# Half of each image's mix computed two images later, inside the first projection, with the block's result kept in the output array

### Which function is being tuned?

```python
def _L0_conv_ref(x, ...):                       # layer 0
    residual = x
    h = einsum('bchw,oc->bohw', x, pw1_w) + pw1_b          # first projection
    gap = h.mean(axis=(2, 3))
    scores = sigmoid(relu(gap @ fc1_w.T + fc1_b) @ fc2_w.T + fc2_b)
    mask = top_k(scores, k)                                # k = 128 channels
    h = relu(h)
    offsets = tanh(h.mean(axis=(2, 3)) @ off_w.T + off_b)
    sel = (h * mask)[:, :k]
    outs = [dw_conv(sel, base * (1 + sigmoid(offsets[i, 0])) + tanh(offsets[i, 1]))
            for i, base in enumerate([dw3, dw5, dw7])]     # depthwise 3x3, 5x5, 7x7
    out = einsum('bchw,oc->bohw', concatenate(outs, axis=1), pw_w) + pw_b
    return out + residual                                  # "the block's result", y

def _forward(y, w_in, w_out):                   # layer 1
    x_proj = einsum('bchw,mc->bmhw', y, w_in)              # 16 maps
    f = fftshift(fft2(x_proj, norm='ortho'))
    hist = segment_sum(abs(f).mean(axis=1) * high_mask, angle_bins)   # 180 bins
    peak_angles = two_peaks(smooth(hist))
    gain = where(near(peak_angles) & high_mask, 1.2, where(high_mask, 0.8, 1.0))
    x_enh = ifft2(ifftshift(f * gain)).real
    return y + einsum('bmhw,cm->bchw', x_enh, w_out)       # the mix
```

### Which lines change?

Stage C of images 1 to 6 now mixes only chunks 0 to 15 of the image before, one after every eight channels. Chunks 16 to 31 of image n-2 are mixed in stage A of image n (images 2 to 7): after every even chunk of the projection, one product into PSUM banks 6 and 7 and one addition into `yst`. Image 7's stage C mixes all of image 6, and image 7 itself is mixed at the end as before. The separate DRAM tensor for y is gone: stage D stores y into the output array, the mix loads it from there and stores over it. The table `tap_sum[1]` moves out of `yst` and is loaded after stage A's last chunk and no longer ahead of its first, and stage A's first four loads of x no longer wait for the last projection and for the stores of y. Images 1 and 7 are peeled off the loop. Two small products of the peak search move from PSUM bank 6 to bank 4.

```diff
+LATE = NCH // 2
+NO_MIX, HALF_MIX, FULL_MIX = range(3)
+        enh2 = sb("enh2", [3 * M, 2 * CHUNK], F16)
+        enh_late = [enh2[:, i * CHUNK:(i + 1) * CHUNK] for i in range(2)]
-        tap_sum = [spare[:, 0:TAPS0], yst2[:, 0:TAPS - TAPS0]]
+        tap_sum = [spare[:, 0:TAPS0], xr2[0].rearrange("p h x -> p (h x)")[:, 0:TAPS - TAPS0]]
-        y_dram = nc.dram_tensor("block_out", [KH, P, PIX], F32, kind="Internal").ap()
...
 # SyncE
+            def late_load(n, k):
+                if k >= 2:
+                    sp.wait_ge(late_out[k % 2], (n - 2) * YL + 16 * (k // 2))
+                    sp.sem_inc(passed["sp"], 1)
+                sp.dma_start(yst[k % 2], image(n - 2, LATE + k)).then_inc(y_in[k % 2], 16)
+                px = slice((LATE + k) * CHUNK, (LATE + k + 1) * CHUNK)
+                sp.dma_start(enh_late[k % 2][0:2 * M, :], e_flat[:, px]).then_inc(el_in[k % 2], 16)
+                sp.dma_start(enh_late[k % 2][2 * M:3 * M, :], e_flat[0:M, px]).then_inc(el_in[k % 2], 16)
+
+            def late_store(n, k):
+                sp.wait_ge(late_done, (n - 2) * LATE + (k + 2))
+                sp.sem_inc(passed["sp"], 1)
+                sp.dma_start(image(n - 2, LATE + k), yst[k % 2]).then_inc(late_out[k % 2], 16)
+
+            def phase_a(n, onehots, late):
                 sp.wait_ge(pw_ready, n * NCH + C2)
...
                 if onehots:
-                    sp.wait_ge(xp_ready, n * NCH + C2)
-                    sp.sem_inc(passed["sp"], 1)
-                    for i in range(2):
-                        sp.wait_ge(y_out[i], (n - 1) * YI + (YI + 16))
+                    for s in range(4):
+                        load_x(n, 0, 0, s)
+                        if s < 2:
+                            load_onehot(n, s)
+                    if late:
+                        sp.wait_ge(xp_ready, n * NCH + C2)
                         sp.sem_inc(passed["sp"], 1)
-                sp.dma_start(tap_sum[1], t["taps"][:, TAPS0:TAPS]).then_inc(taps_in, 16)
...
+                        for i in range(2):
+                            late_load(n, i)
+                    for c in range(4, NCH + 4):
+                        if c < NCH:
+                            load_x(n, 0, c // 4, c % 4)
+                        if c % 2 == 0 and c // 2 < NOH:
                             load_onehot(n, c // 2)
+                        k = (c - 5) // 2
+                        if late and c % 2:
+                            late_store(n, k)
+                        elif late and c >= 6 and k + 2 < LATE:
+                            late_load(n, k + 2)
...
                 sp.dma_start(tap_sum[0], t["taps"][:, 0:TAPS0]).then_inc(taps_in, 16)
+                sp.dma_start(tap_sum[1], t["taps"][:, TAPS0:TAPS]).then_inc(taps_in, 16)
...
+            def half_step(n, j, q, first, more):
+                sp.wait_ge(x_used, n * XQ + j * 2 + (NCH + CX + 1 + q))
+                sp.sem_inc(passed["sp"], 1)
+                sp.dma_start(image(n - 1, j * 2 + q), xr[q]).then_inc(out_done[q], 16)
+                if q == 0 and not first:
+                    load_half(n, j, 1, True)
+                if q == 1 and more:
+                    load_half(n, j + 1, 0, True)
+                if more:
+                    load_enhanced_half(j + 1, q)
...
 # VectorE
+            def late_mix(n, k):
+                dve.wait_ge(late_ready, (n - 2) * LATE + (k + 1))
+                dve.wait_ge(y_in[k % 2], (n - 2) * YL + 16 * (k // 2 + 1))
+                dve.sem_inc(passed["dve"], 1)
+                for h in range(KH):
+                    ins = V.tensor_tensor(yst[k % 2][:, h, :], ps[6 + h][:, :], yst[k % 2][:, h, :], ALU.add)
+                ins.then_inc(late_done, 1)
...
                     chunk(n, c // 8, c % 8, more=c < NCH - 2)
+                    if late and c % 2 == 0:
+                        late_mix(n, c // 2)
...
+            def add(n, j, g, mix):
+                if mix == FULL_MIX:
+                    mix_add(n, j, g)
+                elif mix == HALF_MIX and g % 2:
+                    half_add(n, j, g // 2)
...
 # TensorE
+            def late_mix(n, k):
+                pe.wait_ge(el_in[k % 2], (n - 2) * EL + 32 * (k // 2 + 1))
+                pe.wait_ge(late_done, (n - 2) * LATE + (k + 1))
+                pe.sem_inc(passed["pe"], 1)
+                for h in range(KH):
+                    mm = T.matmul(ps[6 + h][:, :], wol[:, h * P:(h + 1) * P], enh_late[k % 2], start=True, stop=True)
+                mm.then_inc(late_ready, 1)
...
                     for c in range(NCH):
                         chunk(n, c // 8, c % 8)
+                        if late and c % 2 == 0:
+                            late_mix(n, c // 2)
...
-                        if mix and c % 4 == 2:
+                        if mix == FULL_MIX and c % 4 == 2:
                             mix_group(n, jj * 2 + i, c // 4)
+                        if mix == HALF_MIX and c % 8 == 6:
+                            half_group(n, jj * 2 + i, c // 8)
...
 # every engine's order of the images
-            with sp.Fori(1, B) as n:
-                phase_a(n, True)
-                phase_c(n, True)
-                phase_d(n)
+            def cycle(n, late, mix):
+                phase_a(n, True, late)
+                phase_c(n, mix)
+                phase_d(n)
+
+            cycle(1, False, HALF_MIX)
+            with sp.Fori(2, B - 1) as n:
+                cycle(n, True, HALF_MIX)
+            cycle(B - 1, True, FULL_MIX)
```

More of the change, by code:

```diff
@@ L246, in build @@
         mix_ready = sem("mix_ready")
+        late_ready, late_done = sem("late_ready"), sem("late_done")
+        y_in, el_in = [sem(f"y_in{i}") for i in range(2)], [sem(f"el_in{i}") for i in range(2)]
+        late_out = [sem(f"late_out{i}") for i in range(2)]
         passed = {e: sem("passed_" + e) for e in ("sp", "pool", "act", "dve", "pe")}
@@ L254, in build @@
         GI, OI = 16 * P // GST, 16 * NCH // XSLOTS
+        YL, EL = 16 * LATE // 2, 32 * LATE // 2
         J4 = NCH // 4
@@ L294, in load_x, with image @@
                 sp.dma_start(xr[s], src).then_inc(x_in[s], 16)
-            def phase_a(n, onehots):
+            def image(n, c):
+                return out_d[bass.ds(n, 1), :, :, bass.ds(c * CHUNK, CHUNK)].rearrange("n h p x -> p (n h) x")
+            def late_load(n, k):
[11 more added lines that the diff above has]
+            def phase_a(n, onehots, late):
                 sp.wait_ge(pw_ready, n * NCH + C2)
@@ L301, in phase_a @@
                 if onehots:
-                    sp.wait_ge(xp_ready, n * NCH + C2)
-                    sp.sem_inc(passed["sp"], 1)
-                    for i in range(2):
-                        sp.wait_ge(y_out[i], (n - 1) * YI + (YI + 16))
-                        sp.sem_inc(passed["sp"], 1)
-                sp.dma_start(tap_sum[1], t["taps"][:, TAPS0:TAPS]).then_inc(taps_in, 16)
[L308 to L311, removed]
-                            load_onehot(n, c // 2)
-                with sp.Fori((HB + 2) // 4 if onehots else 0, J4) as j:
-                    for s in range(4):
-                        load_x(n, 0, j, s)
+                    for s in range(4):
[4 more added lines that the diff above has]
+                        sp.wait_ge(xp_ready, n * NCH + C2)
+                        sp.sem_inc(passed["sp"], 1)
+                        for i in range(2):
+                            sp.wait_ge(y_out[i], (n - 1) * YI + (YI + 16))
+                            sp.sem_inc(passed["sp"], 1)
+                        for i in range(2):
+                            late_load(n, i)
[3 more added lines that the diff above has]
+                        if c % 2 == 0 and c // 2 < NOH:
+                            load_onehot(n, c // 2)
+                        k = (c - 5) // 2
[3 more added lines that the diff above has]
+                            late_load(n, k + 2)
+                else:
+                    with sp.Fori(0, J4) as j:
+                        for s in range(4):
+                            load_x(n, 0, j, s)
                 sp.wait_ge(hb_ready, n * NCH + (NCH + CX))
@@ L340, in load_y @@
                 sp.sem_inc(passed["sp"], 1)
-                sp.dma_start(xr[s], y_dram[:, :, bass.ds((j * 4 + s) * CHUNK, CHUNK)].rearrange("h p x -> p h x"))\
-                    .then_inc(x_in[s], 16)
+                sp.dma_start(xr[s], image(n - 1, j * 4 + s)).then_inc(x_in[s], 16)
             def store_out(n, j, s):
@@ L347, in store_out, with store_enhanced @@
                 sp.sem_inc(passed["sp"], 1)
-                sp.dma_start(out_d[bass.ds(n - 1, 1), :, :, bass.ds((j * 4 + s) * CHUNK, CHUNK)]
-                             .rearrange("n h p x -> p (n h) x"), xr[s]).then_inc(out_done[s], 16)
-            def start_mix(n, gated):
+                sp.dma_start(image(n - 1, j * 4 + s), xr[s]).then_inc(out_done[s], 16)
+            def store_enhanced(n):
                 for i in range(2):
@@ L354, in start_mix @@
                     sp.sem_inc(passed["sp"], 1)
```

(143 more changed lines are left out.)

4 lines of the change are left out of this document (2 added, 2 removed).

### What did one profiled run look like?

One profiled execution on the slowest core, in us unless ns is written; L12 is line 12 of the kernel. 1 busy time (PEld: TensorE's weight loads), 2 busy tenths in 40 slices (PEclk: granted clock), 3 DMA queues, 4 the chain that ended last, 5 costly groups with the idle time before them and its releaser, 6 DMA issues.

```text
span 4519.9 us, 105047 instructions
## 1 busy us (share of the span) xinstructions
PE 3794.8 (84%) x31008; PEld 2497.6 (55%) x31008; DVE 3274.9 (72%) x5949; ACT 2788.0 (62%) x4521; POOL 1538.9 (34%) x1416
## 2 busy tenths in 40 slices
PE   7799979799797987879979889797897888887962
PEld 4684557545575455754567445673466735566440
DVE  5785679766796767966679567895679955797653
ACT  5677656575575755756657566566656666665730
POOL 1336213371143702446024450335403262132610
PEclk9899999999898999999989999899998999999975
DMA  5369739995499944999459984699847997389949
GB/s 163 114 192 375 252 107 312 327 392 192 124 325 329 384 167 146 328 340 353 162 175 336 352 325 143 208 341 354 294 136 235 334 368 261 119 283 325 380 142 305
DMA packets 736261, 1186.40 MB, mean 262 GB/s; under 512 B 120574, under 2 KB 386223, under 8 KB 735952
## 3 DMA queue, kind: packets, MB, share of 16 engines
q1 hardware_dynamic: 686800, 1144.60, 73.3%
q0 software_dynamic: 49152, 37.87, 3.8%
HBM read 666.27 MB, written 478.15 MB: 253 GB/s over the span
## 4 chain that ended last, share of the span: by engine, by line
PE 29%; issue 26%; POOL 14%; DVE 14%; SPq 7%; DMA 5%; ACT 3%; POOLq 0%; DVEq 0%; ACTq 0%
POOL work L537 13%; PE ps L1322 8%; PE ps L1234 5%; SPq L386 3%; PE ps L1218 3%; DVE work L922 2%; DVE work L773 2%; DMA work<-conv_out 2%; PE ps L1223 2%; PE ps L1241 2%; DMA out<-xr 2%; PE ps L1377 1%; DVE work L927 1%; PE ps L1230 1%; POOL ends L518 1%
## 5 line engine op out<-in xcount | busy, mean ns | idle before, releaser
L1322 PE MATMUL ps<-work,arena 128*128 128x384 f16 x3072 | 1045.2, 340 | 118.7 <-DVE work L927 54.6
L502 POOL DMA_DIRECT2D ends<-arena x384 | 210.2, 550 | 2027.0 <-DVE arena L782 1191.7
L1377 PE MATMUL ps<-work,pwh 128*128 128x512 f16 x3072 | 735.7, 383 | 183.2 <-issue 124.5
L1322 PE MATMUL ps<-work,side 128*128 128x224 f16 x3072 | 805.8, 262 | 2.7 <-ACT side L599 1.3
L1322 PE MATMUL ps<-work,ends 128*128 128x192 f16 x3072 | 763.7, 249 | 0.0
L978 DVE SCALAR_TENSOR_TENSOR yst<-ps,xr 128x512 f32<-128x512 f32 x512 | 329.9, 686 | 547.5 <-PE ps L1377 287.4
L922 DVE TENSOR_TENSOR work<-work,k_mask 128x2304 f16<-128x2304 f16 x512 | 691.8, 1351 | 5.8 <-PE ps L1322 2.0
L1377 PEld LDWEIGHTS ps<-work,pwh 128*128 128x128 f16 x3072 | 284.6, 98 | 607.2 <-issue 305.4
L537 POOL TENSOR_TENSOR work<-arena,work 128x1536 f16<-128x1536 f32 x128 | 425.9, 3329 | 547.1 <-ACT work L648 547.1
L1322 PEld LDWEIGHTS ps<-work,arena 128*128 (+1 forms) x3072 | 442.3, 144 | 254.5 <-issue 229.5
L537 POOL TENSOR_TENSOR work<-work 128x1536 f16<-128x1536 f32 x128 | 433.4, 3386 | 169.4 <-ACT work L648 169.4
(11 more groups left out here) (202 smaller groups left out, 6631.6 us busy)
## 6 DMA issues: line engine op xcount, KB each, us to landing
xr<-in_x SPq DMA_DIRECT2D x512, 512.0 KB, 7.6
block_out<-yst SPq DMA_DIRECT2D x256, 512.0 KB, 6.6
xr<-block_out SPq DMA_DIRECT2D x256, 512.0 KB, 6.0
out<-xr SPq DMA_DIRECT2D x256, 512.0 KB, 5.1
conv_out<-work SPq DMA_DIRECT2D x512, 192.0 KB, 4.8
conv_out<-yst SPq DMA_DIRECT2D x512, 192.0 KB, 4.7
work<-conv_out SPq DMA_DIRECT2D x64, 1536.0 KB, 9.8
arena<-conv_out SPq DMA_DIRECT2D x56, 1536.0 KB, 9.5
```

The costliest lines, as they stand in the source:

```text
L1322: return T.matmul(out, lhs, rhs, start=start, stop=stop, skip_group_check=True)
L1377: mm = T.matmul(ps[2 * g + h][:, :], w[:, q, h * P:(h + 1) * P], parts[d][:, 2 - q if g else q], start=(i == 0 and q == 0), stop=(i == 2 a ...
```

### What were the times without the change?

| | |
|---|---|
| median of 3 runs | 4525.29 us (4517.11 to 4525.91) |
| the profiled execution's own time | 4521.71 us |
| its span | 4519.9 us |
| PE busy | 3794.8 us (84%) |
| DVE busy | 3274.9 us (72%) |
| ACT busy | 2788.0 us (62%) |
| POOL busy | 1538.9 us (34%) |
| mean DMA rate | 262 GB/s |
| granted TensorE clock, mean | 0.934 |

### What happened to the run time?

Run time went up by 1.4%.

The changed kernel takes 4583.78 us (median, 4571.12 to 4590.92) against 4522.86 us for the kernel before on the same chip, a ratio of 1.0136 with a 95% interval of 1.0118 to 1.0154. It is slower by 61 us, where 39 us less was forecast. The spans of the two profiled executions differ by 58.2 us (4578.1 and 4519.9).

A forecast was written before the change was run, and what follows sets the result against it. The prediction took VectorE to bound stage C and TensorE stage A. Stage C and its end save 126 us, stage A costs 87 us, so 39 us less, about 4486 us, with a range of 4445 to 4528 us.

The forecast's parts named there:

- Stage C bounded by VectorE, stage A by TensorE: Mid stage C VectorE is busy 19.90 of 20 us; in stage A TensorE is busy 19.86, VectorE 11.25.
- The late half's work: Stage A, images 2 to 7: 12.3 us of TensorE products plus 2 us in the peak search, counted as 14.5 us each.
- The late half's transfers: Stage A: the 87 us counted for six images holds products and peak search only, no time for late loads and stores.
- strongest way to the other side: Stage A: loads of x wait in SyncE's order behind a late store's landing; 134 us, giving 4620 us; slower had chance 0.15.
- Stage C, forecast as 19 us less an image: Images 1 to 6 lose 16 chunks of two VectorE additions, 21.8 us; counted as 19 us with TensorE nearly setting the pace.
- The end of stage C: At stage C's end, 2 us less waiting an image, as fewer transfers stand in the queues.
- Earlier loads of x and the peeled images' cold code: Stage A's earlier x loads may give a little back, the peeled images' cold code may take as much; no size given.

### Why was the prediction wrong?

The outcome is 61 us more against 39 us less forecast. Below, stage A is the first projection, stage C the convolution, and the late half is chunks 16 to 31 of an image's mix, which the change computes in stage A. The main cause of the loss is one step: the forecast counted the late half's work in stage A and set its transfers at nothing, and these transfers stood in SyncE's queue behind a wait that made TensorE stall (51 of the 61 us). A second step was mis-sized and matters nearly as much for the forecast: stage C was to give 114 us and gave 68.1. Even with the stall taken out by another order of issue the kernel took 4532.73 us, 46 us above the forecast and above its range.

**Stage C bounded by VectorE, stage A by TensorE: right.** With one mix a step, VectorE's step in stage C of the kernel before was 5.93 us with hardly a gap (two low-tap operations in a row, L918, with one mix addition, L946, between them); in the first projection TensorE was busy for 19.86 of 20 us.

```profile
2444.40 0.96 DVE L918 TENSOR_TENSOR work<-psv,work 128x768 f16<-128x768 f32 x1
2445.28 1.28 DVE L946 TENSOR_TENSOR xr<-ps,xr 128x512 f32<-128x512 f32 x2
...
2450.33 0.96 DVE L918 TENSOR_TENSOR work<-psv,work 128x768 f16<-128x768 f32 x1
```

**The late half's work, forecast as 12.3 us of TensorE and 2 us for the peak search, 14.5 us an image (the two terms add up to 14.3): nearly right.** With all late products and additions in place but nearly all their transfers left out, stage A took 135.2 us against 122.5, which is 12.7 us. The parts were not those of the forecast. Two products in a row hold TensorE for 0.54 us (2172.41 to 2172.95 in the timeline), not for twice the listed 386 ns, since matmuls overlap; so 16 such pairs are 8.6 us. Of the 13.0 us that image 4 lost in that run, 5.8 us came in the first 16 chunks and 7.2 us in the last 16, which hold most of the peak search.

**The late half's transfers, forecast as free: the step that failed.** The forecast had the right family of mechanism as its strongest way to the other side (something late in SyncE's single order holds the loads of x), but put it at 15% and named the wrong wait, the landing of a late store. The wait was that of the one-hot loads, which bring the tables for the next piece of the histogram. It was there before the change, in a stage in which TensorE was busy all the same: the trace of the kernel before has one-hot loads (L327) at 2168.02, 2176.22 and 2184.44 us, each held until a histogram piece had ended, with only loads of x (L294) behind them.

```profile
2168.02 0.35 SPq L327 DMA_DIRECT2D work<-in_onehot  x1
2168.62 2.31 SPq L294 DMA_DIRECT2D xr<-in_x  x2
2176.22 0.35 SPq L327 DMA_DIRECT2D work<-in_onehot  x1
2176.82 2.31 SPq L294 DMA_DIRECT2D xr<-in_x  x2
```

The change put the late load behind them, and the late load feeds a product that stands ahead of the next histogram piece in TensorE's order. That closed a loop: piece, one-hot load, late load, late product, next piece. From chunk 4 to chunk 8 of image 4 it took 26.6 us, where the kernel before took 16.7 us and the changed kernel with the one-hot loads moved behind the late loads 17.7 us; over the six images that is 8.6 us of stall each. A change of order alone, the one-hot loads moved behind the late loads, brought the kernel from 4583.78 to 4532.73 us, 51 of the 61 us of the loss, and stage A from 145.7 to 137.2 us. With the transfers left out it took 4516.75 us, within noise of before. The clock took part in the stall: the granted clock was 0.83 over the 20 us that hold TensorE's wait of 2.76 us, and behind that wait two products that take 0.60 us at full clock took 1.01 us. The granted clock fell at the end of that wait: it was 1.00 from 2181.5 to 2183.8 us and 0.50 from 2184.0 to 2190.7 us.

The timeline of TensorE behind that wait, in the changed kernel:

```profile
2184.24 1.01 PE L1381 MATMUL psv<-enh,wol 48*128 48x512 f16 x2 [2.76 <-DMA enh<-enhanced]
2185.18 1.04 PE L1348 MATMUL ps<-work,w1h 128*128 128x512 f16 x2
2186.01 1.06 PE L1348 MATMUL ps<-work,w1l 128*128 128x512 f16 x2
2186.86 1.06 PE L1353 MATMUL ps<-work,w1h 128*128 128x512 f16 x2
```

A pair of 512-column matmuls starts every 0.84 us here and every 0.44 us at full clock (2172.95 to 2173.39), the lower and the higher of the two levels, 1.2 and 2.4 GHz. The Trainium skill, "TensorE: Matmul & The Clock Gate", section "Wait — 56ns, not 53.3ns?", gives 426.7 ns from start to start at the lower level and 215.7 ns at the higher for 512 columns; the trace agrees, with 420 and 220 ns.

**Stage C, forecast as 19 us less an image: the sign was right, the size was not; it was 11.6 us.** Two things made it smaller. First, an addition was priced at twice its listed mean, 1.36 us. What a step loses is seen in VectorE's timeline of the changed kernel, by the distance of two low-tap operations (L1025), with a mix addition (L1062) between them or without:

```profile
2410.93 0.96 DVE L1025 TENSOR_TENSOR work<-psv,work 128x768 f16<-128x768 f32 x1
...
2415.87 0.96 DVE L1025 TENSOR_TENSOR work<-psv,work 128x768 f16<-128x768 f32 x1
2416.74 1.28 DVE L1062 TENSOR_TENSOR xr<-ps,xr 128x512 f32<-128x512 f32 x2
...
2421.80 0.96 DVE L1025 TENSOR_TENSOR work<-psv,work 128x768 f16<-128x768 f32 x1
2426.73 0.96 DVE L1025 TENSOR_TENSOR work<-psv,work 128x768 f16<-128x768 f32 x1
2428.85 1.29 DVE L1062 TENSOR_TENSOR xr<-ps,xr 128x512 f32<-128x512 f32 x2 [1.16 <-DMA xr<-out]
```

4.94 us without, 5.93 us with: a mix costs 0.99 us, and 16 of them 15.8 us. The two additions overlap (1.28 us together) and fill gaps that are there without them. The kernel before could have said so: image 0, which has no mix, took 158.4 us for stage C, images 1 to 6 took 190.0 us on average, 0.99 us a chunk. The forecast had reckoned instead with TensorE taking over the pace, which it does not: its waits in stage C end with VectorE's Toeplitz matrices (21.7 us in 15 waits in image 4).

Second, the mix of stage C now runs through two `xr` slots where it had four, so each load waits for the store from its own slot to land. In image 4 VectorE waited within the stage for `xr` from the output 4 times, 2.9 us, and the last line above is such a wait; over images 1 to 6 it is 21.9 us, 3.6 us an image, and 7.5 us in image 6 alone. A gap of 4.2 us is to be explained (15.8 - 11.6), and these waits are most of it. That more slots would give them back was not tried.

**The end of stage C, forecast as 2 us less waiting: right.** The gap between the convolution and the pointwise product fell from 16.2 to 14.0 us for images 1 to 6. The forecast's reason, fewer transfers in the queues, was not tested by itself; in the last 20 us of image 4's stage C the DMA share is 0.80, where before it was 1.04.

**Earlier loads of x and the peeled images' cold code, forecast as cancelling out: the peeling gave time back.** The gaps from the pointwise stage to the next image's first projection fell by 11.6 us in sum, and 10.8 us of that are two gaps: image 1 to 2, from 22.5 to 17.9 us, and image 6 to 7, from 23.6 to 17.4 us. In these two the kernel before turned its loop over images, and the changed kernel runs into or out of a peeled image. At each turn of the loop, in both kernels, TensorE waits 5.0 to 5.8 us for the first projection's first product; at these two, and from image 0 to 1 in both kernels, it does not. The four gaps that are still turns of the loop fell by 0.7 us in all, so the earlier loads of x gave next to nothing there. No run peels the images alone, and what TensorE's wait at the turn is made of was not followed up.

**The pointwise stage, of which the forecast says nothing:** it grew by 16.2 us in sum. It was 1206.0 to 1221.3 us in the four variants of the changed kernel that were run, also in the one with the late half left out, against 1199.4 us before, one trace of each kernel. All of the growth is in images 1 to 6: image 0 takes 149.3 us before and after, image 7 takes 150.5. These two store y into the output array as well, so that array alone does not explain it. What lengthens the stage stays open.

The sum of the forecast was 126 us less in stage C and behind it against 87 us more in stage A. Measured it was 83 us less (68.1 + 14.9) against 139 us more, with 4.6 us more in the rest (16.2 - 11.6).

### What carries over to other kernels?

A transfer put into an engine's single queue inherits every wait that stands ahead of it. Before such a change, write down for each wait what releases it, and follow whether that release comes, in any engine's order, after the work that the new transfer feeds; if it does, the queue and the engine take turns, and each turn leaves part of a landing uncovered: here TensorE waited 2.76 us in one turn and 3.02 us in the next. Moving the load that had to wait behind the new transfers was worth 51 us here. To price work on an engine that runs at its limit, compare two stretches of the trace with and without that work, such as a first image that lacks it, and not the listed durations, which overlap.

### What did the runs show of the hardware?

Neighbouring operations overlap on both engines: two additions of 682 ns each together took 1.28 us and cost a step 0.99 us, and two matmuls listed at 386 ns each held TensorE for 0.54 us. A wait of 2.76 us in a stage that otherwise kept TensorE busy was followed by a stretch of 6.5 us at the lower clock (from 2184.24 to about 2190.7 us, when the 128-column matmuls went back from 0.31 to 0.22 us); behind the next wait, of 3.02 us, a pair of products took 0.59 us, so not each such wait lowers the clock. At 296 GB/s of DMA traffic the projection ran with TensorE busy for 20.00 of 20 us, so a DMA share of 0.90 cost it nothing in that stretch. At a turn of the loop over images TensorE waited 5.0 to 5.8 us for the next image's first product, and it had no such wait where the same code stood unrolled.
